# Column sums of the attention: VectorE reduces and four small products in place of a one-column product per pixel block

## What was changed

The column of ones and its 32 products per stage go. VectorE instead reduces the stored attention, over blocks and over high and low part, to 64 sums per partition: one reduce over the first three groups and one over the last (`column_sums`), each after the low parts of its groups are there. Four float32 products with 64 columns of weights and a column of ones add the partitions, twice so that both halves of PSUM's rows hold the sums, and stand where one product with `fold` stood. At the last stage VectorE copies the result for `sum_moments`, which uses 64 rows now in place of 128. The write of the next stage's first group of high parts waits for the reduces.

```diff
@@ -234,7 +234,8 @@
         var_at, s_at, nb_at = col(164, T), col(168, T), col(172, T)
         mom, sd_a, neg_a, shift, shift2, cross, square = (
             col(o, w) for o, w in ((80, 3 * T), (92, T), (96, T), (100, T), (104, T), (108, T), (140, T)))
-        sum_sb, ones16 = col(144), col(145).bitcast(F16)[:, 0:1]
+        sum_sb = col(144)
+        csum = sb("csum", [P, 2, K], F32)
         rim16 = col(188, 2).bitcast(F16)
         tsum = col(178, T)
 
@@ -271,7 +272,7 @@
         pw_ps = ([banks[:, i, :] for i in (2, 3, 0, 1, 6, 4, 5)]
                  + [banks[:, (2, 3, 0, 1)[(n - AHEAD - 2) % 4], :] for n in range(AHEAD + 2, T * NC)])
 
-        sum_ps, total_ps = banks[:, 7, 0:1], banks[:, 7, 4:5]
+        total_ps = banks[:, 7, 4:5]
         st_ps = banks[:, 7, 0:2]
         PRM0 = 64
         b0_ps, b0_sq = banks[:, 5, 128:128 + K], banks[0:K, 5, 120:121]
@@ -327,7 +328,8 @@
         sm_ok = sem("sm_ok", STAGES * NG)
         ri_ok = sem("ri_ok", STAGES * NG)
         den_ok = sem("den_ok", STAGES * 3)
-        scp_ok = sem("scp_ok", STAGES)
+        csum_ok = sem("csum_ok", 2 * STAGES)
+        tcp_ok = sem("tcp_ok", 1)
         ssum_ok = sem("ssum_ok", STAGES)
         up_ok = sem("up_ok", STAGES)
         upc_ok = sem("upc_ok", STAGES)
@@ -724,6 +726,7 @@
                     act.wait_ge(att_ok, nth(att_ok, b, n + 1))
                     if g == 0 and s > 0:
                         act.wait_ge(up_ok, nth(up_ok, b, s))
+                        act.wait_ge(csum_ok, nth(csum_ok, b, 2 * s))
                     act.activation(attn_highs(g), paired(attn[g % 2]), ACT.Identity).then_inc(ahi_ok, 1)
 
 
@@ -908,9 +911,14 @@
                                          ALU.mult, ALU.mult).then_inc(att_ok, 1)
 
 
-            def totals(b, s):
-                dve.wait_ge(up_ok, nth(up_ok, b, s + 1))
-                dve.tensor_copy(sum_sb, sum_ps).then_inc(scp_ok, 1)
+            def column_sums(b, s, part):
+                lo, hi = ((0, NG - 1), (NG - 1, NG))[part]
+                dve.wait_ge(alo_ok, nth(alo_ok, b, s * NG + hi))
+                if part == 0 and (b > 0 or s > 0):
+                    dve.wait_ge(ssum_ok, nth(ssum_ok, b, s))
+                dve.tensor_reduce(csum[:, part, :],
+                                  a_hl[:, lo * GRP:hi * GRP].rearrange("p i s k -> p k (i s)"),
+                                  AX.X, ALU.add).then_inc(csum_ok, 1)
 
 
             def take_attn(b, g):
@@ -962,6 +970,7 @@
                 dve.wait_ge(ssum_ok, nth(ssum_ok, b, s + 1))
                 dve.tensor_scalar(den, total_ps, EPS_NORM * ATTN_SCALE, EPS_NORM, ALU.add, ALU.mult).then_inc(den_ok, 1)
                 if s == STAGES - 1:
+                    dve.tensor_copy(sum_sb, total_ps).then_inc(tcp_ok, 1)
                     spread_x(b)
                     take_attn(b, 1)
                 dve.wait_ge(den_ok, nth(den_ok, b, 3 * s + 1))
@@ -1145,7 +1154,8 @@
                             softmax(b, s * NG + g, g)
                         if g >= 1:
                             normalise(b, s * NG + g - 1, g - 1)
-                    totals(b, s)
+                    column_sums(b, s, 0)
+                    column_sums(b, s, 1)
                     if s == STAGES - 1:
                         take_attn(b, 0)
                     rebase(b, s)
@@ -1227,7 +1237,6 @@
             dve.memset(fold[:], 0.0)
             dve.memset(gavg[:], 1.0 / GROUP)
             dve.memset(one_c, 1.0)
-            dve.memset(ones16, 1.0)
             dve.memset(dwt_c, -below(DW_THRESH))
             dve.memset(pwt_c, -below(PW_THRESH))
             dve.memset(onesf, 1.0)
@@ -1370,8 +1379,6 @@
                     nt = g * GRP + i
                     mm(up_ps, a_hl[:, nt].rearrange("p s k -> p (s k)"), featT[:, nt, 0, :],
                        start=(nt == 0), stop=False, skip_group_check=True)
-                    mm(sum_ps, a_hl[:, nt].rearrange("p s k -> p (s k)"), ones16,
-                       start=(nt == 0), stop=(nt == NT - 1), skip_group_check=True)
                 for i in range(GRP):
                     nt = g * GRP + i
                     half = slice(i % 2 * K, i % 2 * K + K)
@@ -1406,9 +1413,10 @@
                     mm(mom_ps[:, T + t:T + t + 1], upd[0:K, t * P:(t + 1) * P], den[0:K], start=True, stop=True)
 
 
-            def sum_moments():
+            def sum_moments(b):
+                pe.wait_ge(tcp_ok, nth(tcp_ok, b, 1))
                 for t in range(T):
-                    mm(mom_ps[:, t:t + 1], base[:, t * P:(t + 1) * P], sum_sb, start=True, stop=True)
+                    mm(mom_ps[:, t:t + 1], base[0:K, t * P:(t + 1) * P], sum_sb[0:K], start=True, stop=True)
 
 
             def square_moments(b):
@@ -1469,7 +1477,7 @@
                 pe.wait_ge(sw_hi[k_sw], 32 * swap_use(b, n))
                 for xs in range(2):
                     if xs == 1 and n == 0:
-                        sum_moments()
+                        sum_moments(b)
                         square_moments(b)
                     if xs == 1 and n + NR < NQ:
                         recon(b, n + NR)
@@ -1555,8 +1563,14 @@
                         turn_attn(b, 0)
                     else:
                         keep_warm(WARM_COPY, 0)
-                    pe.wait_ge(scp_ok, nth(scp_ok, b, s + 1))
-                    mm(total_ps, fold[:], sum_sb, start=True, stop=True).then_inc(ssum_ok, 1)
+                    pe.wait_ge(csum_ok, nth(csum_ok, b, 2 * s + 2))
+                    if b > 0 and s == 0:
+                        pe.wait_ge(tcp_ok, nth(tcp_ok, b, 0))
+                    for part in range(2):
+                        for h in range(2):
+                            ins = mm(total_ps[h * K:(h + 1) * K], csum[:, part, :], one_c,
+                                     start=(part == 0), stop=(part == 1), skip_group_check=True)
+                    ins.then_inc(ssum_ok, 1)
                     pe.wait_ge(upc_ok, nth(upc_ok, b, s + 1))
                     mm(up_ps, fold[:], upd, start=True, stop=True).then_inc(fold_ok, 1)
                     if s < STAGES - 1:
```

## The program it belongs to

```python
# x: (16, 512, 64, 64); K = 64 bases, 4096 pixels, 3 stages; _gn is a group norm over 32 groups
def em_attention(feats, bases):                 # layer 0
    f = feats.reshape(B, C, H * W)
    b = l2norm(bases, axis=1)
    for _ in range(3):
        attention = softmax(einsum('bcn,bck->bnk', f, b), axis=2)
        attention_normed = attention / (EPS + sum(attention, axis=1))   # column sums over the pixels
        b = l2norm(einsum('bcn,bnk->bck', f, attention_normed), axis=1)
    return einsum('bck,bnk->bcn', b, attention).reshape(B, C, H, W)
x = x + em_attention(_gn(x), bases)
# layer 1: h = prune(relu(bn(depthwise3x3(_gn(x))))); h = prune(relu(bn(pointwise(h)))); x = x + h
...
```

## The kernel as it stood

| what | value |
|---|---|
| median of 3 runs | 652.72 us (652.27 to 714.21) |
| profiled execution's own time | 651.05 us |
| its span, slowest core | 649.3 us |
| all cores' spans | 641.7 to 649.3 us |
| mean granted TensorE clock | 0.974 to 0.981 |
| TensorE matmul (PE) busy | 580.8 us, 89% |
| VectorE (DVE) busy | 433.6 us, 67% |
| ScalarE (ACT) busy | 365.5 us, 56% |
| GpSimd (POOL) busy | 182.1 us, 28% |
| chain that ended last | DVE 39%, PE 37%, ACT 8%, issue 7%, DMA 7% |

### Its profile

One profiled execution on the slowest core, in us unless ns is written; L12 is line 12 of the kernel. 1 busy time (PEld: TensorE's weight loads), 2 busy tenths in 40 slices (PEclk: granted clock), 3 DMA queues, 4 the chain that ended last, 5 costly groups with the idle time before them and its releaser, 6 DMA issues.

```text
span 649.3 us, 16754 instructions; the slowest of 8 cores (641.7 to 649.3 us)
## 1 busy us (share of the span) xinstructions
PE 580.8 (89%) x7285; PEld 330.3 (51%) x7285; DVE 433.6 (67%) x695; ACT 365.5 (56%) x521; POOL 182.1 (28%) x131
## 2 busy tenths in 40 slices
PE   0468799999999999999968989999899999999992
PEld 0348647484544444444435946575354445444441
DVE  4697674464699999776785973555579999531233
ACT  0597542223269887857747551222338887875552
POOL 1366023332026663200012023232015674400000
PEclk9978999999999999999998999999999999999997
DMA  8900010003656525335360410003625632020333
GB/s 241 325 27 1 3 65 6 1 9 126 187 136 166 139 62 181 121 130 162 111 246 1 134 65 3 2 3 130 179 72 163 172 83 65 2 112 24 125 130 130
DMA packets 28411, 65.57 MB, mean 101 GB/s; under 512 B 5898, under 2 KB 14130, under 8 KB 26930
## 3 DMA queue, kind: packets, MB, share of 16 engines
q1 hardware_dynamic: 27760, 64.35, 32.0%
q10 hardware_dynamic: 578, 0.15, 0.1%
HBM read 35.82 MB, written 17.83 MB: 83 GB/s over the span
## 4 chain that ended last, share of the span: by engine, by line
DVE 39%; PE 37%; ACT 8%; issue 7%; DMA 7%; POOL 1%; SPq 0%; DVEq 0%; ACTq 0%
PE banks L1513 14%; DVE banks L1055 13%; PE banks L1336 8%; PE banks L1371 6%; DVE feat L987 5%; DVE pad L1016 4%; DVE feat L1083 4%; DVE bn_s L834 3%; DMA y<-feat 3%; PE banks L1378 3%; DMA att<-pad 2%; DMA stage<-x 2%; ACT pix L704 1%; PE banks L1354 1%; ACT work L698 1%
## 5 line engine op out<-in xcount | busy, mean ns | idle before, releaser
L1513 PE MATMUL banks<-pix,w 128*128 128x512 f16 x768 | 170.1, 382 | 1.4 <-ACT work L667 0.9
L1486 PE MATMUL banks<-pad,diag 64*64 64x512 f16 x648 | 146.9, 380 | 2.5 <-DMA att<-pad 2.5
L1488 PE MATMUL banks<-att,diag 64*64 64x512 f16 x648 | 147.0, 380 | 0.0
L1490 PE MATMUL banks<-att,diag 64*64 64x512 f16 x648 | 147.0, 380 | 0.0
L1492 PE MATMUL banks<-pad,diag 64*64 64x512 f16 x648 | 146.9, 380 | 0.0
L1513 PEld LDWEIGHTS banks<-pix,w 128*128 128x128 f16 x768 | 74.9, 99 | 92.1 <-issue 3.7
L1486 PEld LDWEIGHTS banks<-pad,diag 64*64 64x64 f16 x648 | 67.3, 107 | 59.8 <-issue 9.0
L1055 DVE SCALAR_TENSOR_TENSOR banks<-feat,small,banks 128x1024 f32<-128x1024 f32 (+1 forms) x72 | 91.2, 1269 | 1.5
L563 POOL TENSOR_TENSOR pix<-work,pix 128x1024 f16<-128x1024 f32 x32 | 68.3, 2134 | 83.3 <-ACT pix L675 83.3
L685 ACT ACTIVATE att<-banks,c,i 128x512 f32<-128x512 f32 x64 | 49.4, 777 | 49.6 <-PE banks L1513 39.7
L1492 PEld LDWEIGHTS banks<-pad,diag 64*64 64x64 f16 x648 | 67.3, 107 | 7.5
(11 more groups left out here) (219 smaller groups left out, 1045.0 us busy)
## 6 DMA issues: line engine op xcount, KB each, us to landing
stage<-x SPq DMA_DIRECT2D x32, 512.0 KB, 4.9
y<-feat SPq DMA_DIRECT2D x64, 256.0 KB, 2.8
att<-pad SPq DMA_DIRECT2D x128, 82.5 KB, 2.4
pad<-x SPq DMA_DIRECT2D x3, 2048.0 KB, 11.2
stage<-x SPq DMA_DIRECT2D x2, 2048.0 KB, 10.1
stage<-x SPq DMA_DIRECT2D x2, 1024.0 KB, 9.6
att<-x SPq DMA_DIRECT2D x1, 2048.0 KB, 19.6
feat<-x SPq DMA_DIRECT2D x1, 2048.0 KB, 22.1
```

The source lines that it names most:

```text
L1486: mm(out[1][0:H], diag[0:H, t % 2, ws, i, 0, :], img16[0:H, xs, r + HR:r + ROWS, dx:dx + WW], start=first, stop=end)
L1488: mm(out[1][H:P], diag[0:H, t % 2, ws, i, 1, :], swap[0:H, k_sw, xs, dy:dy + HR, dx:dx + WW], start=first, stop=end)
L1490: mm(out[0][0:H], diag[H:P, t % 2, ws, i, 1, :], swap[H:P, k_sw, xs, dy:dy + HR, dx:dx + WW], start=first, stop=end)
L1513: ins = mm(pw_ps[n], w16[:, t, ws, u * P:(u + 1) * P], hid[:, j, t, hs, :], start=(t == 0 and ws + hs == 0), stop=(t == T - 1 and ws == 1))
```

## On the chip

The edit cost 1.6% of the run time.

The changed kernel is slower: the ratio of its time to that of the kernel before is 1.0158 (95% interval 1.0118 to 1.0198), about 10.3 us of 652.5. The medians over all runs, 671.7 us against 652.5, hold disturbed runs, which every ratio here leaves out. The profiled execution took 661.94 us, its cores spanned 651.4 to 660.2 us (before: 641.7 to 649.3), and the mean granted TensorE clock was 0.965 to 0.977 (before: 0.974 to 0.981).

A forecast was written before the change was run, and what follows sets the result against it. The prediction took TensorE to set the pace in the updates of the three stages. It summed -4.5 + 1.6 + 1.8 to about -1 us, giving 651.5 us, with a range of 647 to 657 us.

The forecast's parts named there:

- What the removed products cost: TensorE's update stream: removing 32 small products saves about 0.9 us a stage, nearer 0.5 in the first; 4.5 us over six.
- The pace of the reduces: VectorE's two reduces: near 1.05 ns an element, about 3.4 us for 3,072 and 1.2 us for 1,024, off the path.
- The first image's first stage: Preparation of the taps keeps VectorE until about 93.5 us, sums come at 98.1, the fold moves back about 1.6 us.
- The four float32 products: TensorE, before the fold: eight passes, 1.0 us against 0.3 us of room; taken as 0.3 us a stage, 1.8 in all.
- The rival: VectorE's strided float16 reduces run at 2.7 ns an element, hold each fold back nearly 5 us, about 680 us; chance 0.06.

## Afterwards

### Why the prediction was wrong

The prediction was 651.5 us, hardly any change, in a range of 647 to 657. The changed kernel took 1.0158 times the time before, which is about 663 us: still within 2%, to which the prediction had given a chance of 0.92, but outside its range, and 10.3 us slower than before where 1 us faster was expected.

The main cause is that VectorE's reduces bring the column sums too late, because they read at 1.76 ns an element and not at about 1.05. With the reduces cut to a part of their elements, and all else of the change kept, the kernel took 649.65 us, 0.9946 of the time before. With the same elements read in the order of memory it took 650.28 us, 0.9958, and the long reduce took 3.35 us in place of 5.47. That kernel has every other cost of the change and the pace that the prediction had assumed, and it lands within 2 us of the predicted 651.5: the slower pace, with the clock that falls behind the longer waits, carries the kernel from the forecast to the measured time.

- **What the removed products cost.** The prediction priced the 32 one-column products of a stage by the slot they hold in TensorE's stream, 0.03 us each, 0.9 us a stage and 4.5 us in all. The way of counting held; a stage was priced too high. Leaving 31 of the 32 out of the kernel before made a stage shorter by 0.71 us and the ratio 0.9932 (0.9905 to 0.9959), about 4.4 us.
- **The pace of the reduces: this step failed.** The estimate came from a reduce of 512 float32 elements that lie side by side (0.68 us), and was applied to float16 elements 128 bytes apart. It gave 3.4 and 1.2 us; the trace has 5.47 and 1.85. Both reduces of the second stage should have ended before the update and ended about 1.6 us after its copy began; TensorE, idle for 1.16 us, could start the fold (the product that adds the halves of the update) only 2.0 us after the copy began, where before it was 0.66. Against the 0.71 us saved a later stage is 0.61 us longer. The Trainium skill, "SBUF — State Buffer", section "Door 1: The DMA port swizzle", says that SBUF is read in lines of 16 bytes, that consecutive accesses to one line run at full bandwidth and that each access which crosses to a new line pays a penalty. The trace agrees in direction: with every element in another line the pace is 1.76 ns against 1.05. The Trainium skill, "VectorE: DVE Perf Modes", section "The perf-mode tier table", has the reduce in the 1x mode for bf16 and fp32 data alike. The trace agrees in that float16 side by side gained next to nothing over float32: the two float16 reduces, 1.20 us for 1,024 elements and 3.35 for 3,072, leave a fixed part of 0.13 us, and less the same part the float32 reduce, 0.68 us for 512, comes to an estimated 1.07 ns an element beside 1.05.
- **The first image's first stage: named, and too small because of the pace.** The prediction saw that the preparation of the taps (VectorE's work on layer 1's depthwise weights) keeps VectorE until 93.5 us and that the sums would hold the fold back there, and gave it 1.6 us. The stage lost 6.2 us between the copy of the update and the new bases (5.21 us before, 11.45 after), about 4.0 of them by the longer wait. With the elements read in the order of memory the same stretch took 6.60 us, a loss of 1.4 with the clock at 1.00, close to what was predicted. So this term failed by the pace, and by the clock that fell behind the longer wait, and not by its own reasoning.
- **The clock: left out of the sum.** While TensorE waited those 3.7 us its granted clock fell: 0.69 and 0.75 in the two windows of 6 us that follow 97 us, where both showed 1.00 before. The fold took 2.07 us in place of 1.13, not far from the factor of two between the clock's levels, 2.4 and 1.2 GHz. All eight cores showed it (0.72 to 0.86 from 97 to 109 us). With 16 more warming products in that gap (products whose result is not used and that only keep TensorE busy) the clock stayed at 1.00, the small products came as late as before, and copy to bases took 9.2 us: 2.3 us of the loss is the clock. The kernel's ratio was then 1.0124 (1.0090 to 1.0158), which touches that of the changed kernel, so this share rests on the trace and not on the total. The Trainium skill, "TensorE: Matmul & The Clock Gate", section "What's actually happening", has the same two levels and ties them to how busy the array has been; the trace agrees, by the 2.07 and 1.13 us of one and the same fold. The second image's first stage, where the wait was 2.0 us, lost 2.2 us between copy and bases on a core that kept its clock (7.25 us in place of 5.04) and 3.6 us on the two cores of eight whose clock fell behind the wait (8.69 us and clock 0.79 from 402 to 410 us on the slowest core, 8.68 us and 0.79 from 394 to 402 on another).
- **The four float32 products: priced too high.** The prediction allowed 0.3 us a stage, and up to 1.0 us for them to run. At the full clock they took 0.40 us in all, and with the reduces cut short, so that the sums are there in time, the fold of the second stage started 0.75 us after the copy in place of 0.66: 0.1 us.
- **The rival.** The way to slower that the prediction gave, reduces at a worse pace that end behind the update, is what happened, at 1.76 ns an element where it had supposed 2.7. It was given a chance of 6% for over 2% slower, and no share of it had gone into the likeliest case.

The sum closes to a microsecond or two: 6.2 us in the first stage of the first image, 2.2 to 3.6 in that of the second, and four times 0.61 for the later stages (measured on the second stage of the first image) make 10.9 to 12.3 us, less some tenths that the cheaper update gives in each first stage, beside 10.3 measured. Between the slowest cores of the two kernels the delay is 12.1 us behind the last fold and 10.9 at the end. Moving the preparation of the taps behind the first stage's bases, with the slow reduces kept, brought the ratio down to 1.0075 (1.0046 to 1.0104): about half the loss hung on that one piece of work in front of the sums.

### What to carry to other kernels

Work moved from a busy engine to an idle one is only free if its result is there when the next step needs it, so its duration must be priced in its own access pattern: a reduce across an interleaved layout reads elements far apart, and here that cost 1.76 ns an element against 1.05. Look for the one place where the idle engine is not idle: about half of this loss came from there. Where the delayed result holds TensorE back for some microseconds, add what the fallen clock costs behind the wait, or fill the gap.

### What was not expected of the hardware

- A VectorE reduce over float16 elements 128 bytes apart takes 1.76 ns an element, over the same elements side by side 1.05 ns (5.47 against 3.35 us for 3,072).
- Four float32 products with 64 columns of weights and one column of data, eight passes, took 0.40 us from first to last, 0.05 us a pass. In the kernel before, eight passes with 128 columns of weights, on other data, took 0.98 us; no run changed the width alone.
- In one execution the wait in the first image's first stage (3.7 us on the slowest core) brought the granted clock down on all eight cores; in the second image's first stage waits of 1.8 to 2.0 us did so on two of the eight, and cores with the same 2.0 us kept theirs at 1.00.
